# Score look-up of a graph attention layer: byte codes compared directly, or turned into bf16 by ScalarE first

**Trace summary.** One profiled execution on the slowest core, in us unless ns is written; L12 is line 12 of the kernel. 1 busy time (PEld: TensorE's weight loads), 2 busy tenths in 40 slices (PEclk: granted clock), 3 DMA queues, 4 the chain that ended last, 5 costly groups with the idle time before them and its releaser, 6 DMA issues.

```text
span 4436.5 us, 44676 instructions
## 1 busy us (share of the span) xinstructions
PE 2475.1 (56%) x14741; PEld 1869.0 (42%) x14742; DVE 2229.0 (50%) x3475; ACT 555.5 (13%) x1106; POOL 1010.0 (23%) x959
## 2 busy tenths in 40 slices
PE   2947982888887989955000004773001100699994
PEld 2621222777777963334000004663001000699973
DVE  5888986777772010146000006999980000355574
ACT  0000001444442420001000001221011000000000
POOL 0041001000000000027777770000017777100000
PEclk9555556888887989978555557997555555555566
DMA  3013321332333547822221110000023321022120
GB/s 111 1 39 94 108 79 24 134 144 119 141 133 131 189 181 265 301 77 51 52 49 47 47 47 8 0 0 29 0 90 91 73 52 47 9 62 70 32 60 13
DMA packets 122332, 354.98 MB, mean 80 GB/s; under 512 B 41231, under 2 KB 42990, under 8 KB 114172
## 3 DMA queue, kind: packets, MB, share of 16 engines
q1 hardware_dynamic: 59532, 171.96, 11.0%
q10 hardware_dynamic: 31472, 146.88, 9.1%
q0 software_dynamic: 31232, 34.90, 4.4%
HBM read 229.07 MB, written 124.48 MB: 80 GB/s over the span
## 4 chain that ended last, share of the span: by engine, by line
PE 37%; issue 27%; DVE 13%; POOL 12%; another core or an unknown queue 6%; DMA 2%; DVEq 2%; ACT 1%; SPq 0%; ACTq 0%; POOLq 0%
POOL ring L637 10%; PE PS L1219 8%; PE PS L1143 6%; PE PS L958 3%; PE PS L1107 3%; DVE big L1733 3%; PE PS L1067 2%; PE PS L1044 2%; PE PS L1115 2%; PE PS L1041 2%; PE PS L981 1%; PE PS L1217 1%; PE PS L982 1%; PE PS L988 1%
## 5 line engine op out<-in xcount | busy, mean ns | idle before, releaser
L637 POOL DMA_INDIRECT ring<-d_h,idx_lin x784 | 789.2, 1007 | 251.8 <-issue 251.5
L1851 DVE TENSOR_TENSOR big<-PS,big 128x800 f32<-128x800 f32 x196 | 193.0, 985 | 601.6 <-remote 511.6
L1168 PE MATMUL PS<-big 128*125 128x128 bf16 x784 | 133.7, 297 | 606.1 <-issue 461.0
L1219 PEld LDWEIGHTS PS<-arena,s_ring 128*128 128x128 f32 x1968 | 437.7, 330 | 10.2 <-issue 1.6
L1219 PE MATMUL PS<-arena,s_ring 128*128 x1968 | 432.5, 414 | 5.6 <-issue 5.6
L1168 PEld LDWEIGHTS PS<-big 128*125 128x125 bf16 x784 | 106.5, 209 | 653.0 <-issue 470.0
L1041 PE MATMUL PS<-big,qa 128*128 128x225 bf16 x1050 | 294.0, 292 | 114.0 <-DVE big L1733 112.3
L1901 DVE TENSOR_TENSOR big<-big,PS 128x512 f32 x123 | 84.7, 688 | 509.1 <-PE PS L1219 196.0
L1178 PE MATMUL PS<-big,arena 125*128 125x200 bf16 x2352 | 255.4, 262 | 123.9 <-ACT arena L857 97.2
L1044 PE MATMUL PS<-big,qa 128*128 128x150 bf16 x2100 | 312.0, 254 | 0.0
L1733 DVE TENSOR_TENSOR big<-big,qa 128x900 bf16<-128x900 bf16 x525 | 296.8, 622 | 0.0
(11 more groups left out here) (432 smaller groups left out, 4217.9 us busy)
## 6 DMA issues: line engine op xcount, KB each, us to landing
big<-d_blk SPq DMA_DIRECT2D x24, 2000.0 KB, 7.7
d_blk<-big ACTq DMA_DIRECT2D x13, 3125.0 KB, 9.0
big<-d_blk SPq DMA_DIRECT2D x25, 1562.5 KB, 6.3
d_blk<-arena ACTq DMA_DIRECT2D x12, 3125.0 KB, 9.0
big<-d_blk SPq DMA_DIRECT2D x12, 2250.0 KB, 8.1
d_stash<-ring SPq DMA_DIRECT2D x98, 256.0 KB
arena<-d_stash ACTq DMA_DIRECT2D x98, 256.0 KB
ring<-d_h,idx_lin POOLq DMA_INDIRECT x784
```

What stands on the lines that cost most here:

```text
L637: pool.indirect_dma_start(ring[:, HALF * h + s, :], None, table, bass.IndirectOffsetOnAxis(ap=idx_lin[:, CH * i + s:CH * i + s + 1], axis= ...
L1168: mm = nc.tensor.matmul(bank(4 + j, NP, P, s * P), free(look_hot[:, 0:1], [[CB, NP]], j * CB * W + s), ident_bf, start=True, stop=True)
L1219: mm = nc.tensor.matmul(PS[:, bass.ds(place[s] + j % SUMS * BANK, D)], marks[:, j % 2, s, :], arena[:, bass.ds(at[s], D)], start=False, st ...
L1851: v_.tensor_tensor(picked.rearrange("p (s h k) -> p s h k", s=CB, h=H), free(PS[:, 0:1], [[BANK // 2, CB], [NB, H], [1, NB]], 2 * j * BANK ...
```

**Timings so far.**

- Time, median of 3 runs: 4446.56 us (4439.31 to 4448.44)
- The profiled execution: 4438.5 us, span 4436.5 us
- PE busy: 2475.1 us, 56%
- VectorE (DVE) busy: 2229.0 us, 50%
- ScalarE (ACT) busy: 555.5 us, 13%
- GpSimd (POOL) busy: 1010.0 us, 23%
- Granted TensorE clock, 400 to 640 us: 0.50 of full speed, 1.2 GHz
- 400 to 480 us: PE, DVE, ACT busy: 78.62, 78.80, 0.00 us
- 560 to 640 us: PE, DVE, ACT busy: 77.84, 78.06, 0.00 us

**Reference program.**

```python
def _L0_gnn_ref(h, emb_rel, loop_weight, attn_w1, attn_w2, src, dst, etype):
    loop = h @ loop_weight
    hs = h[src]; hd = h[dst]; r = emb_rel[etype]        # 200 relation types
    z = concatenate([hs, hd, r], axis=1)
    e = leaky_relu(z @ attn_w1 @ attn_w2, negative_slope=0.01)[:, 0]
    m = segment_max(e, dst)
    ex = exp(e - m[dst])
    a = ex / segment_sum(ex, dst)[dst]
    agg = segment_sum(a[:, None] * hs, dst)
    ...
    return relu(where(deg > 0, agg, h) + loop)
```

**Modification.** ScalarE copies the two low codes of each chunk from bytes into a ring of four bf16 tiles (`code_bf`), and VectorE compares those. The high codes stay bytes. The four transfers of a group are issued on SyncE's queue, on the same condition as before. The table `uv3` gets 128 columns (47 of them zero), so that the first two matmuls write 128 partitions.

```diff
--- before.py
+++ after.py
@@ -194,8 +194,10 @@
         at += 2 * LC
         pick_row = arena[:, at:at + P].bitcast(BF16)
         at += P
-        uv3 = arena[:, at:at + 2 * (MIX + 1) // 2].bitcast(BF16).rearrange("p (j m) -> p j m", j=2)
-        assert at + MIX + 1 <= LOW and NB * D + N + 4 * P <= LOW
+        uv3 = arena[:, at:at + P].bitcast(BF16).rearrange("p (j m) -> p j m", j=2)
+        CBUF = 4
+        code_bf = arena[:, CODES:CODES + CBUF * LC].bitcast(BF16).rearrange("p (b q m) -> p b q m", b=CBUF, q=2)
+        assert at + P <= LOW and CBUF * LC <= CODES and NB * D + N + 4 * P <= LOW
         T2 = over(NP, NB * D).rearrange("p (b f) -> p b f", b=NB)
         AT0 = taken[0]
         big = sb("big", [P, NB * HD])
@@ -423,7 +425,7 @@
             rows16_in rows16_ready rows16_tr rows16_sb tabs_in h3_out stash_got0 stash_got1 stash_out0 stash_out1
             places_ready chunk_in0 chunk_in1 chunk_in2 chunk_in3 acc_zero marks_ready step_mm step_added
             post_tr post_sb0 post_sb1 post_mm post_out
-            code_in0 code_in1 lk_ready lk_hot lk_mm lk_prod lk_acc score_sb score_out score_in""".split()
+            code_in0 code_in1 code_bf lk_ready lk_hot lk_mm lk_prod lk_acc score_sb score_out score_in""".split()
         S = {n: sem(n) for n in names}
 
 
@@ -530,9 +532,22 @@
                 for j in range(d.shape[1]):
                     sp.dma_start(flat[j * EP:(j + 1) * EP].rearrange("(p c) -> p c", p=P), zrow[:]).then_inc(S["fills_zero"], 16)
 
+            def code_loads(first, end):
+
+                for g in range(first, end):
+                    buf, done = codes[g % 2], S[f"code_in{g % 2}"]
+                    if g >= 2:
+                        sp.wait_ge(S["lk_prod"], LG * (g - 1))
+                    for j, q, first, n in ((0, 0, 0, NP), (1, 1, 0, TH), (2, 2, 0, 3 * NB), (3, 2, 3 * NB, 6)):
+                        sp.dma_start(buf[first:first + n, q, :], bass.AP(d_code.tensor, d_code.offset + j * EP + g * LG * LC, [[0, n], [1, LG * LC]])).then_inc(done, 16)
+
+            sp.wait_ge(S["codes_out"], 16 * 4)
+            sp.wait_ge(S["lk_ready"], 2)
+            sp.wait_ge(S["lin_sb"], 1)
+            code_loads(0, 2)
             sp.wait_ge(S["fill_out"], 16 * NB)
-            sp.wait_ge(S["codes_out"], 16 * 4)
             sp.dma_start(fa0, d_fa0.rearrange("(p c) k -> p (c k)", p=P)).then_inc(S["fill_in"], 16)
+            code_loads(2, LGROUPS)
 
             sp.wait_ge(S["alpha_ready"], 1)
             sp.dma_start(d_al0.rearrange("(p c) k -> p (c k)", p=P), qa[:, 0:C]).then_inc(S["alpha_out"], 16)
@@ -727,15 +742,13 @@
             act.dma_start(d_start.rearrange("(b p) o -> p b o", p=NP), free(nfl[:, 2, 0:1], [[1, NB], [1, 1]]), allow_slow_non_contiguous=True).then_inc(S["start_out"], 16)
             act.wait_ge(S["start_out"], 16)
             act.dma_start(free(r16_f, [[1, NW16], [1, 1]]), bass.AP(d_start.tensor, d_start.offset, [[0, 1], [TW16, NW16], [1, 1]]), allow_slow_non_contiguous=True).then_inc(S["r16_in"], 16)
-            act.wait_ge(S["codes_out"], 16 * 4)
-            act.wait_ge(S["lk_ready"], 2)
-            act.wait_ge(S["lin_sb"], 1)
-            for g in range(LGROUPS):
-                buf, done = codes[g % 2], S[f"code_in{g % 2}"]
-                if g >= 2:
-                    act.wait_ge(S["lk_prod"], LG * (g - 1))
-                for j, q, first, n in ((0, 0, 0, NP), (1, 1, 0, TH), (2, 2, 0, 3 * NB), (3, 2, 3 * NB, 6)):
-                    act.dma_start(buf[first:first + n, q, :], bass.AP(d_code.tensor, d_code.offset + j * EP + g * LG * LC, [[0, n], [1, LG * LC]])).then_inc(done, 16)
+            for j in range(LCHUNKS):
+                buf, o = codes[j // LG % 2], j % LG * LC
+                act.wait_ge(S[f"code_in{j // LG % 2}"], 64 * (j // LG // 2 + 1))
+                if j >= CBUF:
+                    act.wait_ge(S["lk_hot"], j - CBUF + 1)
+                nc.scalar.activation(code_bf[0:NP, j % CBUF, 0, :], buf[0:NP, 0, o:o + LC], ACT.Copy)
+                nc.scalar.activation(code_bf[0:TH, j % CBUF, 1, :], buf[0:TH, 1, o:o + LC], ACT.Copy).then_inc(S["code_bf"], 1)
             act.wait_ge(S["lk_acc"], LCHUNKS)
             for g in range(2):
                 n = min(P, LCHUNKS - P * g)
@@ -978,8 +991,8 @@
                 pe.wait_ge(S["lk_hot"], j + 1)
                 if j >= 4:
                     pe.wait_ge(S["lk_prod"], j - 3)
-                nc.tensor.matmul(bank(j % 4, MIX, LC), uv3[0:NP, 0, 0:MIX], lk[0:NP, 0, j % 2, :], start=True, stop=False)
-                nc.tensor.matmul(bank(j % 4, MIX, LC), uv3[0:TH, 1, 0:MIX], lk[0:TH, 1, j % 2, :], start=False, stop=True).then_inc(S["lk_mm"], 1)
+                nc.tensor.matmul(bank(j % 4, P, LC), uv3[0:NP, 0, :], lk[0:NP, 0, j % 2, :], start=True, stop=False)
+                nc.tensor.matmul(bank(j % 4, P, LC), uv3[0:TH, 1, :], lk[0:TH, 1, j % 2, :], start=False, stop=True).then_inc(S["lk_mm"], 1)
 
             def look_sum_up(j):
 
@@ -1549,12 +1562,11 @@
                 if j == TABLES_AT + 1:
                     window_tables()
                 if j < LCHUNKS:
-                    buf, o = codes[j // LG % 2], j % LG * LC
-                    v.wait_ge(S[f"code_in{j // LG % 2}"], 64 * (j // LG // 2 + 1))
+                    v.wait_ge(S["code_bf"], j + 1)
                     if j >= 2:
                         v.wait_ge(S["lk_mm"], j - 1)
-                    v_.tensor_scalar(lk[0:NP, 0, j % 2, :], buf[0:NP, 0, o:o + LC], part_f[0:NP, 0:1], None, ALU.is_equal)
-                    v_.tensor_scalar(lk[0:TH, 1, j % 2, :], buf[0:TH, 1, o:o + LC], part_f[0:TH, 0:1], None, ALU.is_equal).then_inc(S["lk_hot"], 1)
+                    v_.tensor_scalar(lk[0:NP, 0, j % 2, :], code_bf[0:NP, j % CBUF, 0, :], part_f[0:NP, 0:1], None, ALU.is_equal)
+                    v_.tensor_scalar(lk[0:TH, 1, j % 2, :], code_bf[0:TH, j % CBUF, 1, :], part_f[0:TH, 0:1], None, ALU.is_equal).then_inc(S["lk_hot"], 1)
                 if j:
                     buf, o = codes[(j - 1) // LG % 2], (j - 1) % LG * LC
                     v.wait_ge(S["lk_mm"], j)
```

**Effect.** The kernel needs nearly the same time, 0.44% more.

The changed kernel took 4462.37 us (median of 8 runs, 4456.36 to 4467.96), the kernel before on the same chip 4442.54 us (8 runs, 4438.54 to 4448.44). The ratio is 1.0044, with a 95% interval of 1.0034 to 1.0055: slower by 19.8 us.

What follows compares the result with a forecast made beforehand. The code load loop was taken to bound the look-up: +16 us over 26 groups, less about 3 given back, on 4446.6 us gives 4459 us, 8 times in 10 between 4438 and 4476.

Steps and rivals of the forecast that it cites:

- a second limit is as long already: Score look-up: loading codes into a buffer until its next release takes 10.28 us per group, against 10.15 us of computing.
- puts the conversions between landing and comparison: Look-up's load loop: ScalarE's two conversions add 1.15 us with a handoff; shorter comparisons give back 0.3.
- The loop becomes 11.0 to 11.1 us: Look-up's load loop per group after the change, claimed 0.6 us above the pace of 10.43 us.
- The 26 groups that were to pay: Look-up: 26 of the 28 groups hang on the load loop, claimed +16 us together.
- the first and last groups and the stall around the tables: Parts of the look-up that loads don't bound, claimed to give back about 3 us.
- the +13 us: Claimed net loss of the look-up, added to 4446.6 us to give 4459 us; slower had a chance of 0.60.
- The clock matters little: TensorE in the look-up: a faster clock would only make it wait for the loads.
- the wider operand costs nothing: Look-up matmuls: the wider stationary operand was claimed to have no visible cost.
- The way to the other side: Look-up: loads alone on SyncE's queue land in about 7 us, loop 9.6 us, 21 us less, 4426 us; faster 0.13.
- the expected gain: Look-up: shorter bf16 comparisons on VectorE bring a group of computing from 10.15 us to about 9.1.
- the 0.13 us that was guessed: VectorE in the look-up: each bf16 comparison shorter by perhaps 0.13 us than about 478 ns.
- the computing limit: Look-up: computing per group about 9.1 us, with TensorE's three matmuls at 1.2 GHz taking 1.28 us per chunk.

**Why the prediction was right, and which of its terms were off.**

**The main cause.** The loss of 19.8 us (ratio 1.0044, 1.0034 to 1.0055) comes from ScalarE's conversion of the first chunk of each group, which stands in the loop from a load's landing to the release of the buffer for the next load. The loop was 10.28 us where computing waits for the load before (8.69 load, 1.59 comparisons and product) and is 11.19 after (8.69 load, 1.18 conversion, 1.32 comparisons and product); on average over 20 groups 10.40 and 11.28 us, and 20 x 0.88 = 17.6 of the 17.96 us by which the stage ends later. One edit shows it: with only the first chunk of each group compared as bytes, and the 168 other conversions kept, the kernel took 1.0004 of the time of the kernel before (0.9994 to 1.0015), at 10.38 us per group.

**"VectorE seems to be the limit, but a second limit is as long already": right.** Busy shares of 78.8 of 80 us for VectorE hid a load loop of nearly the same length beside it: VectorE waited for 10 of the 28 loads, 10.6 us in all. With a third code buffer alone the kernel before took 0.9974 of its time (0.9962 to 0.9986) at 10.15 us per group: computing was the shorter of the two limits by 0.25 us only. So a cut of VectorE's work could bring little while the two buffers stayed.

**"The change leaves the load and its release as they are, and puts the conversions between landing and comparison": right, and nearly exact.** The prediction added 1.15 us and took off 0.3; the trace shows 1.18 and 0.27. The ring of four converted chunks does not hide this, because of the order of the work: ScalarE can only convert what has landed, and VectorE issues the first comparison of a group ahead of the last product of the group before, which is what frees the buffer. So, after the first two, each load starts only when the load before it has landed and its first chunk is converted and compared; the two buffers never load at the same time, and the conversion's latency is paid once in every group.

**"The loop becomes 11.0 to 11.1 us, 0.6 more than the pace now": the term that was too small.** The mean measured 11.28 us, 0.88 more. The prediction's own parts, 1.15 added and 0.3 given back, are 0.85 more per group. It came to 0.6 by adding them to a single loop of 10.28 us (11.13, put as 11.0 to 11.1; 11.19 measured), and by comparing that with 10.43 us, the mean of five groups of which one took 11.15 us because its load landed late, 9.56 us after its issue. Mean against mean, its parts give 10.43 + 0.85 = 11.28 us, the pace that was measured.

**The 26 groups that were to pay, less 3 us for the first and last groups and the stall around the tables: too little given back.** 26 x 0.88 = 22.9 us, and the stage became 17.96 us longer, so 4.9 us did not come. The two errors work against each other: 0.28 us too little for each of 26 groups is 7.3 us, 1.9 us too little given back takes some of it off, and the +13 us would have been +18, the 17.96 of the stage. The other 1.9 us of the measured 19.8 are not traced to anything; the unchanged code behind the stage varies by more. The forecast of 4459 us, against 4462.37 measured, also started from 4446.6 us, while the kernel before took 4442.54 over eight runs: it had the mechanism and two thirds of the size, and part of the closeness of the two times is luck.

**"The clock matters little, the wider operand costs nothing": right for this kernel.** The chain of waits in the changed kernel holds no matmul, though the clock went from 0.50 of full speed to between 0.73 and 0.78; no run held the clock down to price it alone. With the conversion left out but SyncE's queue and 128 columns kept, the ratio was 1.0000 (0.9990 to 1.0009). With 81 columns in the changed kernel it was 1.0049 (1.0032 to 1.0066). The Trainium skill, "DMA: Bandwidth & Descriptors", section "Issuing engines are not separate DMA queues", says that transfers started from different engines run on the same 16 DMA engines, and that starting them on several engines at once saves only the time of the issue. The trace agrees, with 8.69 us from first issue to landing on either queue, and 1.39 and 1.36 us for four issues.

**The way to the other side that the prediction named, loads landing in 7 us on a queue of their own, did not occur.** The load that both chains show took the same 8.69 us; the 25 loads behind the first that ScalarE waited for in the changed kernel took 8.6 to 9.6 us.

**Where the expected gain went.** It is there, behind the load loop. The bf16 comparison took 345 ns in place of 478, and the next instruction starts 0.26 us after it in place of 0.40, about the 0.13 us that was guessed. The Trainium skill, "VectorE: DVE Perf Modes", section "The perf-mode tier table (the rule you actually need)", has `tensor_scalar` on bf16 in SBUF at its fourfold rate and on fp32 at its twofold one. No run here has an fp32 source, so that ratio is not shown; the trace shows bf16 faster than bytes. With three code buffers the changed kernel took 0.9893 of the time of the kernel before (0.9873 to 0.9914), at 8.28 us per group, with VectorE without a gap. That is faster than the 9.1 us that the prediction had as the computing limit: it counted TensorE at 1.2 GHz, three matmuls in 1.28 us, and the granted clock went to 1.00.

The two edits cross, and the interaction is plain in ratios to the kernel before (the lower row also has SyncE's queue and 128 columns, which with two buffers and bytes gave 1.0000):

| | two buffers | three buffers |
|---|---|---|
| bytes compared | 1.0000 | 0.9974 |
| bf16, converted by ScalarE | 1.0044 | 0.9893 |

**What to carry to other kernels.**

Before an operation is moved to an idle engine, follow one buffer around its whole loop: release, issue, landing, every step until the next release. If that loop is as long as the computing of the group, a stage added behind the landing costs its latency once per group, however idle its engine is; the ring behind it did not help here. Take the load off the loop first: here a third buffer turned a loss of 0.4% into a gain of 1.1%. A release that doesn't queue behind the wait for the next load might do the same; it wasn't tried. And when such a loop is priced, compare a mean with a mean: a single loop without a late load against a mean with one made the forecast a third too small.

**What was not expected of the hardware.**

The clock of TensorE did not go by the width of the operand, nor by the share that PE shows as busy. With bytes compared and 128 columns it stayed at 0.50 (1.2 GHz) from 400 to 560 us, though PE shows 79 of 80 us busy. The timeline has three matmuls in each 1.45 us; back to back at this clock they take 1.28 us, as the rows of the changed kernel show:

```profile
480.47 0.61 PE L987 MATMUL PS<-s_ring,arena 125*128 125x512 bf16 x1
...
480.87 0.63 PE L988 MATMUL PS<-s_ring,arena 100*128 100x512 bf16 x1
...
481.29 0.63 PE L994 MATMUL PS<-s_ring,arena 81*128 81x512 bf16 x1
...
481.92 0.61 PE L987 MATMUL PS<-s_ring,arena 125*128 125x512 bf16 x1
```

In the changed kernel TensorE idled for 2.66 us, then the rounds of three followed each other without a gap, 1.28 us apart, and in the fifth of them the matmuls shortened:

```profile
481.31 0.61 PE L994 MATMUL PS<-s_ring,arena 125*128 125x512 bf16 x1 [2.66 <-DVE s_ring L1569]
...
485.12 0.63 PE L994 MATMUL PS<-s_ring,arena 125*128 125x512 bf16 x1
...
486.40 0.48 PE L994 MATMUL PS<-s_ring,arena 125*128 125x512 bf16 x1
...
487.55 0.39 PE L994 MATMUL PS<-s_ring,arena 125*128 125x512 bf16 x1
```

At 490 to 492 us TensorE stood still, with the clock still at 1.00, and at 494 us, in the first matmuls of the next group, it was 0.50 again. With three buffers it stayed at 1.00 for 160 us, with 128 columns and with 81, although three matmuls of 512 columns then fill only some 0.64 us (half of 1.28, an estimate) of each 1.18 us. The Trainium skill, "TensorE: Matmul & The Clock Gate", section "Part 1: The HAM clock gate (the "warmup" mystery)", has the same two levels, 1.2 and 2.4 GHz, and ties them to how busy the engine has been; the trace agrees on the levels. Why the clock stayed down with the smaller gaps of the byte comparisons and up with the larger ones of three buffers was not tested.
